# Second copies of eight image pairs instead of six scattered within attention, by a table of steps

### What does this kernel compute?

```python
h = jnp.concatenate([tokens(x), text(x_txt)], axis=1)
h = h + attention(_layernorm(h), ...)
t = _layernorm(h)
hs = jax.nn.gelu(jnp.einsum('td,nfd->ntf', t, sw1) + sb1[:, None, :], approximate=False)
shared = jnp.einsum('ntf,ndf->td', hs, sw2) + sb2.sum(axis=0)
probs = jax.nn.softmax(t @ gate_w.T + gate_b, axis=-1)
top_v, top_i = jax.lax.top_k(probs, 2)
cw = jnp.zeros_like(probs).at[jnp.arange(T)[:, None], top_i].add(top_v)
hr = jax.nn.gelu(jnp.einsum('td,efd->etf', t, rw1) + rb1[:, None, :], approximate=False)
oe = jnp.einsum('etf,edf->etd', hr, rw2) + rb2[:, None, :]
out = h + shared + jnp.einsum('etd,te->td', oe, cw)
```

### What does the change do?

A table gives, for each of now eight pairs, the step in which each of its four scatters goes out; steps 19 to 30 hold two or three each, 32 in all in place of 24. The load of a pair's rows (`load_again`, on the SyncE queue) is put one step ahead of its first scatter, and the tagging (`tag_again`, ScalarE) in the step of that scatter. As before the rows of even pairs pass through one buffer and those of odd pairs through the other, and a load waits until the scatters of the pair two ahead of it have landed. The middle part follows the same constant and has 24 pairs, 96 scatters, in place of 26 pairs and 104. The number of early shared pairs stays 18.

```diff
-AGAIN, AGAIN_AT = 6, 18
+AGAIN_STEPS = ((19, 19, 20, 20), (21, 21, 21, 22), (22, 22, 23, 23), (24, 24, 24, 25),
+               (25, 25, 26, 26), (26, 27, 27, 27), (28, 28, 28, 29), (29, 29, 30, 30))
+AGAIN, AGAIN_AT = len(AGAIN_STEPS), AGAIN_STEPS[0][0] - 1
...
-        def again(i):
-
-            k, second = divmod(i - AGAIN_AT, 2)
-            return (k, second) if 0 <= k < AGAIN else (None, second)
+        def again_begins(i):
+
+            return [k for k, at in enumerate(AGAIN_STEPS) if at[0] == i]
+
+        def again_chunks(i):
+
+            return [(k, c) for k, at in enumerate(AGAIN_STEPS) for c in range(4) if at[c] == i]
...
-                k, second = again(i)
-                if k is not None and not second:
+                for k in again_begins(i + 1):
                     load_again(k)
...
-            def scatter_again(k, half):
-
-                pool.wait_ge(tagged, k + 1)
-                for c in (2 * half, 2 * half + 1):
-                    m = CHUNKS[c % 2][1]
-                    pool.indirect_dma_start(
+            def scatter_again(k, c):
+
+                if c == 0:
+                    pool.wait_ge(tagged, k + 1)
+                m = CHUNKS[c % 2][1]
+                pool.indirect_dma_start(
...
-                k, half = again(i - 1)
-                if k is not None:
-                    scatter_again(k, half)
+                for k, c in again_chunks(i):
+                    scatter_again(k, c)
...
-                k, second = again(i - 1)
-                if k is not None and not second:
+                for k in again_begins(i):
                     tag_again(k)
```

More of the change, by code:

```diff
@@ L486, in scatter_rows @@
                     ).then_inc(scattered[buf], 16)
-            def scatter_again(k, half):
-                pool.wait_ge(tagged, k + 1)
-                for c in (2 * half, 2 * half + 1):
-                    m = CHUNKS[c % 2][1]
-                    pool.indirect_dma_start(
-                        out=slots_dram, in_=rows_again[k % 2][0:m, c, :], in_offset=None,
-                        out_offset=bass.IndirectOffsetOnAxis(ap=slot_2nd[0:m, 4 * k + c:4 * k + c + 1], axis=0)
-                    ).then_inc(again_out[k % 2], 16)
+            def scatter_again(k, c):
[3 more added lines that the diff above has]
+                pool.indirect_dma_start(
+                    out=slots_dram, in_=rows_again[k % 2][0:m, c, :], in_offset=None,
+                    out_offset=bass.IndirectOffsetOnAxis(ap=slot_2nd[0:m, 4 * k + c:4 * k + c + 1], axis=0)
+                ).then_inc(again_out[k % 2], 16)
             def sum_biases(n):
```

### What did one profiled run look like?

How to read it: one execution, slowest core, us unless ns; L and a number is a source line. 1 busy time by engine, 2 the same in 40 slices (tenths; PEclk the granted TensorE clock), 3 DMA queues, 4 the chain that set the end, 5 groups by cost and what they waited for, 6 DMA issues and landing times.

```text
span 1246.1 us, 32104 instructions
## 1 busy us (share of the span) xinstructions
PE 1175.9 (94%) x9514; PEld 886.3 (71%) x9514; DVE 968.6 (78%) x2516; ACT 807.2 (65%) x1867; POOL 841.2 (68%) x808
## 2 busy tenths in 40 slices
PE   5899999999999999879999978999999999999998
PEld 2677777777777777654555437989998999964555
DVE  4688998888888888768977656767776777778997
ACT  2566666666766656546555536777777777768877
POOL 4335776666667776558878875777777777776564
PEclk9899999999999999989999999999999999999999
DMA  6133444444444442224344314554444444439998
GB/s 194 50 116 123 131 131 123 125 131 131 129 133 128 131 129 65 68 91 105 103 120 132 103 51 90 92 95 92 90 94 95 92 97 93 92 81 185 205 201 166
DMA packets 208056, 143.53 MB, mean 115 GB/s; under 512 B 119036, under 2 KB 186745, under 8 KB 207892
## 3 DMA queue, kind: packets, MB, share of 16 engines
q1 hardware_dynamic: 166868, 93.93, 29.9%
q0 software_dynamic: 36992, 40.97, 15.2%
q10 hardware_dynamic: 4032, 6.57, 2.0%
HBM read 70.38 MB, written 55.96 MB: 101 GB/s over the span
## 4 chain that ended last, share of the span: by engine, by line
POOL 39%; issue 27%; PE 17%; SPq 11%; DMA 3%; ACT 2%; DVE 1%; POOLq 0%; ACTq 0%; DVEq 0%
POOL slots_dram L1545 10%; POOL slots_dram L483 9%; SPq L1486 6%; POOL y_dram L1556 5%; POOL rstd L524 3%; SPq L1487 3%; POOL rstd L530 2%; SPq L1481 2%; POOL emb L453 2%; POOL slots_dram L493 2%; POOL w_part_lo L473 1%; POOL emb L458 1%; PE bank L1264 1%; PE bank L1305 1%; PE bank L1265 1%
## 5 line engine op out<-in xcount | busy, mean ns | idle before, releaser
L1556 POOL DMA_INDIRECT y_dram<-y_sb,y_row x244 | 266.5, 1092 | 100.3 <-issue 73.3
L1641 ACT ACTIVATE gel_all<-bank,b 128x256 f32<-128x256 f32 x488 | 191.4, 474 | 56.4 <-PE bank L1835 53.0
L1272 ACT ACTIVATE gel_all<-bank,b 128x458 f32<-128x458 f32 x256 | 154.1, 639 | 78.9 <-PE bank L1266 45.7
L1763 DVE CAST hid_all<-gel_all 128x1024 f16<-128x1024 f32 x122 | 85.7, 702 | 114.4 <-ACT gel_all L1641 114.4
L1856 PE MATMUL bank<-w_part_hi,hid_all 128*128 x976 | 170.8, 219 | 0.0
L1858 PE MATMUL bank<-w_part_hi,hid_all 128*128 x976 | 169.7, 219 | 0.0
L1857 PE MATMUL bank<-w_part_lo,hid_all 128*128 x976 | 169.7, 219 | 0.0
L483 POOL DMA_INDIRECT slots_dram<-row_bufs,slot_1st x128 | 131.1, 1024 | 41.7 <-issue 37.7
L1765 DVE TENSOR_TENSOR hid_all<-gel_all,hid_all 128x1024 f16<-128x1024 f32 x122 | 149.5, 1225 | 4.2
L1833 PE MATMUL bank<-xT_r,w_part_hi 128*128 128x256 f16 x488 | 133.9, 274 | 17.2 <-DMA tags_r<-slots_dram 16.2
L1545 POOL DMA_INDIRECT slots_dram<-row_bufs,slot_2nd x104 | 128.4, 1235 | 31.6 <-issue 31.3
(11 more groups left out here) (190 smaller groups left out, 3048.0 us busy)
## 6 DMA issues: line engine op xcount, KB each, us to landing
xin<-in_xmain SPq DMA_DIRECT2D x32, 771.8 KB
x2r_dram<-row_bufs SPq DMA_DIRECT2D x32, 260.0 KB, 2.1
x2t_dram<-x2T SPq DMA_DIRECT2D x32, 229.0 KB, 2.8
row_bufs<-x2r_dram SPq DMA_DIRECT2D x26, 260.0 KB, 2.9
x_cols<-x2t_dram ACTq DMA_DIRECT2D x28, 229.0 KB, 3.1
stage<-in_ffn_w SPq DMA_DIRECT2D x20, 256.0 KB
xin<-in_xrest SPq DMA_DIRECT2D x32, 128.6 KB
y_dram<-y_sb,y_row POOLq DMA_INDIRECT x244
```

The lines of the kernel that those rows point to most:

```text
L1272: act.activation(self.gel[:, f // 2 % 2, f % 2, :], self.up_dst(k, f), ACT.Gelu, bias=self.b1[:, f:f + 1]).then_inc(self.gel_ready, 1)
L1556: pool.indirect_dma_start(out=y_dram, in_=y_sb[:, s, c, :], in_offset=None, out_offset=bass.IndirectOffsetOnAxis(ap=y_row[:, s, c:c + 1], ...
L1641: act.activation(gel[:, s8 % 2, f, :], up_bank[s8 % 2][half][:, (f % 2) * TILE:(f % 2 + 1) * TILE], ACT.Gelu, bias=of_expert(b1, SHARED * ...
```

### What were the times without the change?

| | |
|---|---|
| time, median of 3 executions | 1244.13 us (1242.84 to 1244.92) |
| span of the profiled execution | 1246.1 us |
| TensorE (PE) busy | 1175.9 us, 94% |
| VectorE (DVE) busy | 968.6 us, 78% |
| GpSimd (POOL) busy | 841.2 us, 68% |
| ScalarE (ACT) busy | 807.2 us, 65% |
| scatters of second copies within attention, L493 | 24, first at 363.1 us, last at 533.1 us |
| scatters of second copies in the middle part, L1545 | 104, first at 580.6 us, last at 739.5 us |
| first matmul of the routed tiles, L1833 | 746.4 us |

### What did the forecast say?

With GpSimd's scatters ending earlier, TensorE was taken to bound the seam: -8.8 us idle, -1.5 us low clock, +1 us attention, together -9.3 us, giving 1235.0 us, range 1231.0 to 1241.5.

### Did it help?

New time over old: 0.9889, so faster.

The changed kernel takes 1232.24 us (median of 4, 1226.34 to 1234.91), the kernel before 1244.53 us in the same comparison. The ratio is 0.9889, with a 95% interval from 0.9860 to 0.9919, so 13.8 us less (1244.5 x 0.0111), between 10.1 and 17.4. The two profiled executions have spans of 1246.1 and 1229.2 us, 16.9 us apart.

A forecast was written before the change was run, and what follows sets the result against it.

The forecast's parts named there:

- Eight scatters fewer end the scattering 12.3 us earlier: In the middle part, GpSimd's back-to-back scatters cost 1.54 us each, so eight fewer end 12.3 us earlier.
- The idle stretch of 8.8 us at the seam and its low clock go: Between shared experts and routed tiles, TensorE's 8.8 us of idle time and the clock's fall to 0.61 vanish.
- The 1.5 us that the prediction gave for the clock: At the seam, matmuls no longer run at the low clock, a gain of about 1.5 us.
- The gain stops there ... The other waits for tiles come later, and I expect them to stay: At the seam TensorE becomes the bound, capping the gain at 8.8 us idle plus 1.5 us clock; later tile waits stay.
- Some 3.5 us is slack: The rest of GpSimd's 12.3 us gain, beyond the 8.8 us idle at the seam, brings nothing.
- The eight scatters in attention cost 1 us: In attention, third scatters in eight steps mostly fit GpSimd's waits for VectorE; the excess costs 1 us in all.
- the strongest case for the other side: GpSimd paces attention: third scatters add 12 us, buffer waits hold ScalarE, about 1247 us; no own chance, slower overall 0.06.

### Why was the prediction right in its direction and too small by a third?

The forecast was 1235.0 us, 9.1 us less than before, with 1231.0 us as the lower end. Measured were 12.3 us less by the medians and 13.8 us by the ratio (0.9889, interval 0.9860 to 0.9919). The direction, the earlier end of the scatters and the nearly free attention part held. What the prediction had wrong is what sets the pace behind the seam, the point where TensorE goes over from the shared experts to the routed tiles: it took TensorE, and it was SyncE's row of tile loads.

**The main cause.** The tiles are fed by one engine's queue. SyncE issues 122 tile loads one after the other, beginning when the last scatter has landed. In the kernel before that row took 347.9 us, 2.88 us a load, without SyncE waiting for anything, while TensorE needs 2.78 us for a tile (339 us for all, in executions in which it waited for none). The row of loads therefore set the end of the tiles, and TensorE only caught up with it again and again. Eight scatters fewer in the middle part, where TensorE works on the early shared experts, let the row begin 13.4 us earlier, counted from the middle's first scatter, and that reached the end of the tiles: 7.4 us as an earlier first tile and 7.9 us as shorter tiles (350.2 us to 342.3 us), the latter with some 2 us of a shorter row in it. Eight more scatters in the middle part of the changed kernel took the whole gain away again (1244.3 us), though there by holding up ScalarE and with it TensorE's shared experts. The row of loads itself is shown by another run: with a register load added on SyncE at every fourth tile, 30 x 0.44 = 13.2 us, the changed kernel took 1245.8 us in place of 1232.5 us, 13.3 us more. Within the noise the queue's time went one for one into the total.

**Step by step.**

- *"Eight scatters fewer end the scattering 12.3 us earlier"* was right. From the first scatter of the middle to the first tile load it is 162.0 us before, 148.6 us after and 149.3 us in a second profile of the changed kernel.
- *The idle stretch of 8.8 us at the seam and its low clock go* was right. The wait of 8.2 us is gone, and the granted clock, which after that wait averaged 0.61 over 8 us, between its levels of 1.2 and 2.4 GHz (0.5 and 1.0), is now 1.00, the level of 2.4 GHz, throughout. The 1.5 us that the prediction gave for the clock were about right as TensorE's own time: from its first up projection to that of its sixth tile it is 14.7 us before and 13.4 us after. With the row of loads as the bound they are no gain of their own.
- *"The gain stops there ... The other waits for tiles come later, and I expect them to stay"* is the step that failed. It capped the gain at the idle stretch of 8.8 us and took the nine later waits, 8.0 us, for a property of the tiles. They were the same shortage as the long one: a row of loads slower than TensorE, with no lead. With a lead of some 4 us they fell to 1.1 us. When the loads were held back in the changed kernel, so that TensorE still got its first tile in time, nine waits of 7.9 us in all returned and the tiles took 351.9 us, with a row of loads that was 3.1 us later and, by chance, 10.7 us longer than in the kernel's profile beside it.
- *"Some 3.5 us is slack"*, the rest of GpSimd's 12.3 us, failed with it. It was not slack but lead, and the tiles used it up: in the changed kernel the time from a load's issue to the use of its tile by the down projection is 16.0 us for tile 0, 14.8 us for tile 18, and 12.0 to 12.8 us from tile 60 to tile 114. In the kernel before it is 11.6 to 13.6 us all along from tile 12 to tile 114 (every sixth tile read).
- *The eight scatters in attention cost 1 us* was within what can be resolved, which is 3 us. Added alone to the kernel before, without the loads and taggings that go with them, they gave 1244.9 us beside 1245.3 us (ratio 1.0000, 0.9974 to 1.0026), so the strongest case for the other side, 12 us of longer steps, did not come.

Had the prediction let the 12.3 us of the scatters through to the end of the tiles, its sum would have been 12.3 us less its 1 us for attention, in place of 9.3 us. The profiled pair of executions lies further apart, 16.9 us, and most of the rest is chance: 1.6 us of an earlier middle part (its start lies between 578.3 and 581.7 us over nine profiles) and a loads' row 2.3 us shorter, which itself varies by 10 us.

**What in the profile would have told it.** The chain of waits of the kernel before, taken between 760 and 1090 us, far behind the seam, names SyncE's queue first:

```profile
by line: SPq L1486 20.0%; issue 18.6%; POOL y_dram L1556 16.3%; SPq L1487 8.8%; SPq L1481 6.9%; PE bank L1833 4.3%; PE bank L1835 3.9%; PE bank L1834 3.9%; PE bank L1857 3.8%; PE bank L1856 3.8%; PE bank L1858 3.8%; DMA tags_r<-slots_dram 3
```

The transposing load, the load of the tags and the register load of the address are 35.7% of the chain there, TensorE's lines some 4% each. SyncE waits for no semaphore in this stretch. It issues a load each 2.6 to 2.7 us, of which 1.2 us are the transposing load and 0.4 us the tags, and now and then one of these takes longer, which makes 2.88 us in the mean.

```profile
780.33 1.21 SPq L1486 DMA_TRANSPOSE xT_r<-slots_dram  x1
781.75 0.42 SPq L1487 DMA_DIRECT2D tags_r<-slots_dram  x1
782.96 1.21 SPq L1486 DMA_TRANSPOSE xT_r<-slots_dram  x1
784.37 0.42 SPq L1487 DMA_DIRECT2D tags_r<-slots_dram  x1
785.69 1.21 SPq L1486 DMA_TRANSPOSE xT_r<-slots_dram  x1
```

TensorE's busy share of 97% from 760 to 1090 us hid it: two rows of work within 4% of each other both look busy, and the one that is slower still sets the end.

The Trainium skill (DMA: Bandwidth & Descriptors, section Issuing engines are not separate DMA queues) says that initiating DMAs on several engines saves only the sequencer's time to initiate them, "which is usually small relative to the DMA itself". For these loads the trace does not bear the second half out: the two instructions hold the queue 1.2 and 0.4 us, where the longest flights of a tags' load in the chain above take 3.3 to 3.8 us, and with the load of the address a tile costs the queue 2.6 us or more, whose sum sets the stage. Giving every second load of tags to ScalarE's queue was no way out: ScalarE paid for it, and the kernel before went from 1246.9 to 1279.5 us.

### What carries over to other kernels?

Before you cap a gain at one visible idle stretch, ask whether the waits that follow have the same supplier. A producer that is slightly slower than its consumer turns every microsecond of an earlier start into an earlier end, in small waits all along the stage, until the lead covers the difference of the two paces over the whole stage (here about 9 us, 347.9 against 339 us). Read the chain of waits in the middle of a stage and not only at its start, and compare the period of the issuing queue with that of the engine it feeds. Moving work between two stages pays when it leaves the one that starts a long row and goes where the same engine waits anyway; and a part that is taken off one bound (two of the shared experts' pairs moved from behind the tiles to before them) gives back only what the next bound leaves (7.4 us here and not the 19.8 us expected, since the sums of y became the bound).

### What did the runs show of the hardware?

- Issuing is not free and not steady. A transposing load held SyncE's queue 1.20 us at least, 1.21 us in the median and up to 2.56 us; 21 of the 122 in the kernel before took over 1.4 us, 11 us more in all than at 1.21 us each. Twelve of the tags' loads, 0.42 us in the median, took over 0.6 us, 10.4 us more in all. The row's length over the profiles, 340.6 to 351.3 us, goes with such long issues: what such long issues take beyond the median, both kinds together, is 12.5 and 13.7 us in two profiles with rows of 341.4 and 340.6 us, and 21.4 and 21.5 us in two with rows of 347.9 and 346.9 us. What lengthens them stays open.
- The routed tiles are balanced between three engines once the row of loads has a lead. In the second profile of the changed kernel the chain of waits from 760 to 1080 us goes through GpSimd's scatters of y, two a tile at about 1.1 us and 0.3 us of issue each, so about 2.8 us a tile, the same as TensorE; SyncE's lines are not among the first:

```profile
by line: POOL y_dram L1558 30.5%; issue 22.5%; PE bank L1835 7.5%; PE bank L1859 7.3%; PE bank L1860 7.3%; PE bank L1858 7.3%; PE bank L1837 7.2%; PE bank L1836 7.2%; PE bank L1850 1.8%; POOLq L1558 1.1%; ACT gel_all L1643 0.3%; DVE hid_all
```

- A load of tags issued from ScalarE's queue took 0.38 us in the median by its own record, but 57 of them, with their waits and address loads, made the kernel before 32 us slower. Which of the three it was, was not separated.
